# Expert up-projection with the weights stationary and the tokens streamed

## The diff under test

In the way up the two operands change places: a block of 128 x 128 of the expert's weights is stationary and the tile's 128 tokens are streamed, 16 matmuls of 128 columns in place of 4 of 512. The result is hidden x tokens, which is what the way down takes as its stationary operand, so the two transposes, VectorE's copy behind them and their semaphores go. The up-projection's results take four PSUM banks in a ring in place of two (the other two were the transposes').

```diff
-        HE = bank[2:4]
-        HT = [bank[4], bank[7]]
+        HE = [bank[2], bank[3], bank[4], bank[7]]
...
             def silu(i, r):
                 act.wait_ge(up_done, i + 1)
-                nc.scalar.activation(ge_sb[:, r, :], HE[r][:, 0:HID], ACT.Silu).then_inc(ge_ready, 1)
+                if i >= 2:
+                    act.wait_ge(he_ready, i - 1)
+                nc.scalar.activation(ge_sb[:, r, :], HE[i % len(HE)][:, 0:HID], ACT.Silu).then_inc(ge_ready, 1)
...
             def gated(i, r):
                 dve.wait_ge(ge_ready, i + 1)
-                nc.vector.tensor_tensor(he_sb[:, r, :], ge_sb[:, r, :], HE[r][:, HID:2 * HID],
+                if i >= 2:
+                    dve.wait_ge(down_done, i - 1)
+                nc.vector.tensor_tensor(he_sb[:, r, :], ge_sb[:, r, :], HE[i % len(HE)][:, HID:2 * HID],
                                         ALU.mult).then_inc(he_ready, 1)
-
-            def het_out(i, r):
-                dve.wait_ge(htr_done, i + 1)
-                nc.vector.tensor_copy(het_sb[:, r, :], HT[r][:, 0:HID // 2].bitcast(BF16)).then_inc(het_ready, 1)
...
             def up(i, r):
                 pe.wait_ge(xet_in[i % RING], 16 * (i // RING + 1))
-                if i >= 2:
-                    pe.wait_ge(he_ready, i - 1)
-                for c in range(NC):
-                    mm = nc.tensor.matmul(HE[r][:, :], xet_sb[:, i % RING, c, :],
-                                          w13_sb[:, bass.ds(experts[i], 1), c, :], start=(c == 0), stop=(c == NC - 1))
+                if i >= len(HE):
+                    pe.wait_ge(he_ready, i - len(HE) + 1)
+                for n in range(2 * HC):
+                    cols = slice(n * P, (n + 1) * P)
+                    for c in range(NC):
+                        mm = nc.tensor.matmul(HE[i % len(HE)][:, cols], w13_sb[:, bass.ds(experts[i], 1), c, cols],
+                                              xet_sb[:, i % RING, c, :], start=(c == 0), stop=(c == NC - 1))
                 mm.then_inc(up_done, 1)
 
-            def h_turn(i, r):
-                pe.wait_ge(he_ready, i + 1)
-                for m in range(HC):
-                    mm = nc.tensor.transpose(HT[r][:, m * P // 2:(m + 1) * P // 2].bitcast(BF16),
-                                             he_sb[:, r, m * P:(m + 1) * P], ident_b[:, :])
-                mm.then_inc(htr_done, 1)
+            def down(i, r):
+                pe.wait_ge(he_ready, i + 1)
...
-                    mm = nc.tensor.matmul(YE[r][:, :], het_sb[:, r, m * P:(m + 1) * P],
+                    mm = nc.tensor.matmul(YE[r][:, :], he_sb[:, r, m * P:(m + 1) * P],
                                           w2_sb[:, bass.ds(experts[i], 1), m, :], start=(m == 0), stop=(m == HC - 1))
...
-                if i < TILES:
-                    h_turn(i, i % 2)
```

More of the change, by code:

```diff
@@ L153, in build @@
         he_sb = sb("he_sb", [P, 2, HID], BF16)
-        het_sb = sb("het_sb", [P, 2, HID], BF16)
+        het_place = sb("het_place", [P, 2, HID], BF16)
         late0 = sb("late0", [P, 1024])
@@ L233, in build @@
         ye_out = [sem(f"ye_out{i}") for i in range(YRING)]
-        up_done, ge_ready, he_ready, htr_done, het_ready, down_done = (
-            sem(n) for n in ("up_done", "ge_ready", "he_ready", "htr_done", "het_ready", "down_done"))
+        up_done, ge_ready, he_ready, down_done = (
+            sem(n) for n in ("up_done", "ge_ready", "he_ready", "down_done"))
         ye_ready = [sem(f"ye_ready{i}") for i in range(2)]
@@ L879, in _ @@
                     gated(i + 1, (i + 1) % 2)
-                het_out(i, i % 2)
                 if i % NOS == NOS - 1 or i == TILES - 1:
@@ L1118, in up @@
                 pe.wait_ge(xet_in[i % RING], 16 * (i // RING + 1))
-                if i >= 2:
-                    pe.wait_ge(he_ready, i - 1)
-                for c in range(NC):
-                    mm = nc.tensor.matmul(HE[r][:, :], xet_sb[:, i % RING, c, :],
-                                          w13_sb[:, bass.ds(experts[i], 1), c, :], start=(c == 0), stop=(c == NC - 1))
+                if i >= len(HE):
[5 more added lines that the diff above has]
+                                              xet_sb[:, i % RING, c, :], start=(c == 0), stop=(c == NC - 1))
                 mm.then_inc(up_done, 1)
-            def h_turn(i, r):
+            def down(i, r):
                 pe.wait_ge(he_ready, i + 1)
-                for m in range(HC):
-                    mm = nc.tensor.transpose(HT[r][:, m * P // 2:(m + 1) * P // 2].bitcast(BF16),
-                                             he_sb[:, r, m * P:(m + 1) * P], ident_b[:, :])
-                mm.then_inc(htr_done, 1)
-            def down(i, r):
-                pe.wait_ge(het_ready, i + 1)
                 if i >= 2:
```

## The computation

```python
xb = routed.astype(bf16)                     # 4096 (token, expert) rows, scaled by the gate
for e in range(8):
    h = silu(xb @ w1e.T) * (xb @ w3e.T)      # way up: 512 -> 2 x 256
    oe = (h @ w2e.T)                         # way down: 256 -> 512
    out_r += where(expert_ids == e, oe, 0)
hs = silu(xt @ shared_w1.T) * (xt @ shared_w3.T)
out = hs @ shared_w2.T
out = out.at[token_idx].add(out_r)
```

## The kernel as it stood

| what | before |
|---|---|
| the time, median of 3 | 279.39 us |
| the profiled execution's own time, and its span | 277.92 us, 276.2 us |
| mean granted TensorE clock, share of full | 0.992 |
| PE busy, PEld busy | 246.1 us, 147.3 us |
| DVE, ACT, POOL busy | 170.5, 96.8, 143.1 us |
| L1129, transpose of 128 columns, one record | 219 ns |
| L1122 and L1138, matmul of 512 columns, one record | 379 and 380 ns |

### Profiler output for the unedited kernel

The page is one execution under the profiler, slowest core; times in us unless marked ns, Lnnn a source line. Parts: engine busy times, 40 slices in busy tenths (PEclk is TensorE's granted clock), DMA queues, the critical chain, the costliest instruction groups (busy, mean ns, idle before and its releaser), DMA issues.

```text
span 276.2 us, 3972 instructions
## 1 busy us (share of the span) xinstructions
PE 246.1 (89%) x1115; PEld 147.3 (53%) x1115; DVE 170.5 (62%) x442; ACT 96.8 (35%) x190; POOL 143.1 (52%) x183
## 2 busy tenths in 40 slices
PE   7889698989688999694799997599999999999992
PEld 2334584657355769453558884245454456744440
DVE  0366899855978388856527710376767663156765
ACT  2295215532674253331646110254444532100000
POOL 3049992993277799871854710056777677100000
PEclk9999999999999999998999999999999999999999
DMA  4950960598029800996120735769999940499434
GB/s 116 344 189 26 353 118 1 172 267 171 0 74 230 218 23 9 252 198 198 61 103 18 259 85 95 85 126 195 175 187 173 203 143 24 128 345 323 155 115 152
DMA packets 52084, 42.19 MB, mean 153 GB/s; under 512 B 30302, under 2 KB 42079, under 8 KB 52064
## 3 DMA queue, kind: packets, MB, share of 16 engines
q1 hardware_dynamic: 35808, 26.70, 33.6%
q0 software_dynamic: 9808, 14.95, 24.4%
q10 hardware_dynamic: 6448, 0.29, 2.4%
HBM read 29.14 MB, written 14.88 MB: 159 GB/s over the span
## 4 chain that ended last, share of the span: by engine, by line
PE 55%; POOL 15%; DVE 9%; DMA 9%; issue 5%; ACT 4%; ACTq 2%; SPq 0%; DVEq 0%; POOLq 0%
PE bank L1122 11%; PE bank L1090 10%; PE bank L1138 6%; POOL rows_x L409 5%; PE bank L1071 5%; DMA x_sb<-x_dram 5%; PE bank L1073 5%; PE bank L1072 5%; PE bank L906 3%; POOL xtl_sb L419 3%; DMA rows_x<-xs_sb,slot_i 3%; DVE stat L637 2%; PE bank L930 2%; PE bank L918 2%; PE bank L1129 2%
## 5 line engine op out<-in xcount | busy, mean ns | idle before, releaser
L456 POOL DMA_INDIRECT pairs_y<-ye_sb,dest_i x39 | 38.4, 985 | 37.4 <-DVE dest_i L858 28.1
L1122 PE MATMUL bank<-w_sb,xs_sb 128*128 x156 | 39.9, 379 | 0.5 <-issue 0.5
L409 POOL DMA_INDIRECT rows_x<-xs_sb,slot_i x32 | 31.7, 992 | 10.3 <-issue 8.9
L994 PE MATMUL bank<-ptl_sb,xth_sb 128*128 128x512 f32 (+1 forms) x72 | 28.7, 398 | 2.7 <-DVE x_sb L751 2.1
L1090 PE MATMUL bank<-sw_sb,sh_all 128*128 128x512 f32 x64 | 29.9, 592 | 0.0
L863 DVE TENSOR_TENSOR he_sb<-ge_sb,bank 128x256 bf16<-128x256 f32 x39 | 16.3, 421 | 21.0 <-ACT ge_sb L592 20.7
L996 PE MATMUL bank<-pth_sb,xtl_sb 128*128 128x512 f32 (+1 forms) x72 | 26.5, 368 | 0.0
L995 PE MATMUL bank<-pth_sb,xth_sb 128*128 128x512 f32 (+1 forms) x72 | 26.4, 367 | 0.0
L592 ACT ACTIVATE ge_sb<-bank 128x256 f32<-128x256 f32 x39 | 14.8, 383 | 32.2 <-PE bank L1122 23.8
L1138 PE MATMUL bank<-w_sb,het_sb 128*128 x78 | 23.3, 380 | 1.1 <-DVE het_sb L868 1.1
L419 POOL TENSOR_TENSOR xtl_sb<-xt_sb,xth_sb 128x512 fp32r<-128x512 f32 x16 | 20.2, 1277 | 2.5 <-ACT xth_sb L535 2.5
(11 more groups left out here) (175 smaller groups left out, 498.5 us busy)
## 6 DMA issues: line engine op xcount, KB each, us to landing
x_sb<-x_dram SPq DMA_DIRECT2D x4, 1024.0 KB, 8.0
xt_sb<-x_t_dram SPq DMA_DIRECT2D x4, 1024.0 KB, 5.4
w_sb<-w_t_dram POOLq DMA_DIRECT2D x8, 512.0 KB, 10.9
w_sb<-pairs_y SPq DMA_DIRECT2D x16, 256.0 KB, 5.9
out_dram<-x_sb SPq DMA_DIRECT2D x16, 256.0 KB, 2.0
ctx_sb<-ctx_t_dram SPq DMA_DIRECT2D x4, 512.0 KB, 5.4
w_sb<-w_t_dram POOLq DMA_DIRECT2D x8, 256.0 KB, 11.8
rows_x<-wqk_sb SPq DMA_DIRECT2D x8, 136.0 KB
```

Of the source, the lines that this page charges most:

```text
L409: pool.indirect_dma_start(out=rows_x, out_offset=bass.IndirectOffsetOnAxis(ap=slot_i[:, k, b * T + t:b * T + t + 1], axis=0), in_=rows_sb[ ...
L456: pool.indirect_dma_start(out=pairs_y, out_offset=bass.IndirectOffsetOnAxis(ap=dest_i[:, i:i + 1], axis=0), in_=ye_sb[:, i % YRING, :], in ...
L994: nc.tensor.matmul(O[t % 2][:, m], xth_sb[:, c, cols], ptl_sb[:, c, m], start=(c == 0), stop=False)
L1122: mm = nc.tensor.matmul(HE[r][:, :], xet_sb[:, i % RING, c, :], w13_sb[:, bass.ds(experts[i], 1), c, :], start=(c == 0), stop=(c == NC - 1))
```

## On the chip

Run time went up by 13.8%.

| what | after |
|---|---|
| the time, median of 4 | 318.5 us (317.29 to 319.29); before 279.73 in the same comparison |
| ratio | 1.138, 95% interval 1.1325 to 1.1437 |
| the profiled execution's own time, and its span | 319.29 us, 317.6 us |
| mean granted TensorE clock, share of full | 0.981 |
| PE busy, PEld busy | 286.3 us, 187.4 us |

The kernel is slower by 38.8 us. Nearly all of it lies in the experts' tiles. In the two profiled executions the first up matmul starts at 171.2 us (169.8 before) and the last way down at 273.0 us (231.7 before), so this stretch went from 61.9 to 101.8 us, 39.9 us more. What follows it takes 44.6 us to the end of the span (44.5 before).

What follows compares the result with a forecast made beforehand. TensorE's streaming bounds the tiles before, register-operation issue after: 0.82 us more per tile, 32 us over 39, less 3 to 4 us absorbed, so 279.4 + 28.5 = 308 us, between 292 and 320 us.

Steps and rivals of the forecast that it cites:

- a falling clock: Rival on TensorE's clock: it falls while the array waits for issue, giving up to 320 us; no separate chance given.
- Reading the cost of a pair from the old trace: Down's loads after a wait: 0.12 us apart with a register operation, against 0.01 us for the transposes' without.
- Hidden before, exposed after: Expert tiles: 0.74 us of issue hid behind 1.41 us of streaming; after, 2.23 us of issue bounds 1.35 us of streaming.
- The strongest way to the other side: Rival on TensorE's issue: 0.12 us is first-issue latency after a wait, streaming stays the bound, 277 us; no separate chance given.
- the issue time of a tile: TensorE's sequencer, each expert tile after the change: 18 x 0.124 = 2.23 us, 0.82 us more per tile, 32 us over 39.
- The 3 to 4 us taken in at the ends: TensorE's stalls among first tiles and shared expert's pieces among the last absorb some 3 to 4 us of added issue.
- The small gain from streaming: Expert tiles, by streaming alone: 0.02 to 0.1 us less per tile, 1 to 4 us over 39 tiles.

## Afterwards

### Why the prediction was right, and where it was off

The change was forecast to cost 28.5 us (308 us, range 292 to 320), since TensorE would be bound by issuing a register operation ahead of each of 16 short matmuls; it cost 38.8 us (318.5 us). The mechanism was right and the size too small. The time lies only just inside the range, and the upper end of the range had been given to a falling clock, which did not happen in the stretch that counts. That the range was wide enough is in part luck.

**The cause.** The way up went from 4 to 16 matmuls per tile, and each has a weight address that depends on the expert's number, so each has a register operation on TensorE's sequencer: 624 for 156. A pair of operation and matmul takes 0.12 us to issue, while the array streams 128 columns in 0.056 us. A tile of 18 such pairs is bound by issue and takes 2.57 us on average, for 1.41. The number that shows it: with the address computed once per tile and used by all 16 register-addressed matmuls, the kernel took 275.8 us, with as many matmuls and as many weight loads (15 of the 16 weight blocks were left out of the product). With experts fixed in the program, so without the up's operations, it took 274.2 us; with the operation on half of the up, 281.5 us.

**Reading the cost of a pair from the old trace: right.** The forecast took 0.124 us from two loads of the way down after a wait, where two loads without the operation were 0.01 us apart. In the changed kernel most loads of the up start 0.124 us apart. With the operation on only half of the up a tile took 1.55 us. That the operation's record is only 46 ns long misleads: pairs follow each other at 0.12 us.

**Hidden before, exposed after: right.** In the kernel before, 6 pairs with 0.74 us of issue hid behind 1.41 us of streaming: with fixed experts in its up, so 4 operations fewer in a tile, it took 280.3 us (ratio 1.001, 0.9967 to 1.0052), and a tile 1.41 us.

**The strongest way to the other side**, that operations in a row cost little over their 46 ns and the time is 277 us: it did not happen, the spacing of 0.12 us or more holds over all 16 matmuls.

**The mis-sized term: the issue time of a tile, put at 18 x 0.124 = 2.23 us.** It measured 2.57 us, the mean over 26 tiles. The pairs themselves were priced right; two things were missing from the sum.

- The four waits of a tile, two ahead of the up and two ahead of the way down, cost issue time even when they are long met. Where two of them stand, the loads start 0.23 us apart in place of 0.12 us. Four more met waits made a tile 2.80 us long and the kernel 328.3 us, so some 0.06 us each. The four together come to 0.21 to 0.23 us of the missing 0.34 us.
- The other 0.1 us or so lies inside the up, where about two gaps in each tile are 0.15 to 0.28 us long, for a mean of 0.131 us. What lengthens these gaps no run shows.

Over 39 tiles the missing 0.34 us come to 13 us. That the forecast was off by only some 10 us is due to the next term.

**The 3 to 4 us taken in at the ends: right in kind, too low.** 39 x (2.57 - 1.41) is 45 us, and the stretch of the tiles grew by 39.9 us, so about 5 us were taken in. Some 4 of them lie in the first five tiles, which took 11.7 us for 10.1, 1.6 us more, where 5 x 1.16 = 5.8 us more of issue were to be paid.

**The small gain from streaming: right in sign, somewhat low.** 1 to 4 us were forecast if streaming stayed the bound. The changed kernel with fixed experts was 2.0% faster than the kernel before (ratio 0.980, 0.9726 to 0.988, some 5.5 us). A tile of 1.33 for 1.41 us gives 39 x 0.08 = 3 us of it. The stretch of the tiles was 5.1 us shorter, from 170.6 to 227.4 us for 169.8 to 231.7, so about 2 us more are left. They lie in the first tiles: the sixth up began 7.6 us after the first, against 10.1 us before. There the old kernel's TensorE waited for VectorE once ahead of its transposes and once behind them (2.6 and 1.1 us). The kernel before with fixed experts kept the slow start (10.6 us), so it isn't the fixed addresses that shorten it; which of the waits it is was not run by itself.

**Weight loads as the bound: ruled out.** With fixed experts, 16 matmuls of 128 columns, each with its own bf16 weight load of 98 ns, started 0.056 us apart, so loads of 128 columns hide behind streams of 128 columns. The Trainium skill, page "TensorE: Matmul & The Clock Gate", gives two figures for this. Its section "Back-to-back issue gap" has a sustained 81 ns per matmul of 128 columns with its load; the trace doesn't bear that out here. Its section "Wait — 56ns, not 53.3ns?" has 55.6 ns for 128 columns and 215.7 ns for 512; the trace agrees with both, at 0.056 and 0.215 us.

**The clock.** One rival was a clock that falls while the array waits for issue. The granted clock stood at full speed in every 10 us stretch from 180 to 290 us, though by the fixed-expert spacing the array had, by estimate, only 1.33 us of streaming in each 2.57 us. So it didn't come true where the time was lost. The clock was at half only in the first tiles, from 176 to 178 us, and partly so in the 2 us on either side; no run shows why. There 15 matmuls fell into 2 us, against 16 in 2 us at full clock: the bound isn't in the array.

### What to carry to other kernels

Count instructions that need a new run-time address, not only columns: on TensorE each cost 0.12 us of issue here, so a matmul of 512 columns (0.215 us) hides it and one of 128 columns (0.056 us) does not. If the operand picked at run time is to be cut small, let several matmuls share one computed address, or keep it as the long streamed operand. Before a change that trades few long instructions for many short ones, add up the issue time per iteration, met waits at some 0.06 us included, and compare it with the streaming time. And take the mean over many iterations: the first one looked at here was among the shortest (2.49 us for a mean of 2.57).

### What the runs showed of the hardware that was not expected

- A met wait on TensorE costs some 0.06 us when issue is the bound (2.80 for 2.57 us per tile with four more).
- A register operation of 46 ns with its matmul takes 0.12 us of issue, but 16 matmuls that use one computed register address start 0.056 us apart, like matmuls with fixed addresses.
- It makes no difference whether the register addresses the stationary or the streamed operand (2.57 us per tile in both cases).
- Between pairs there is now and then a longer gap, 0.15 to 0.28 us in place of 0.124 us, about twice in a tile of 18 pairs; it stays open why.
- PE showed 95 to 98% busy in nearly every stretch of a stage that was bound by issue, since the records of short matmuls overlap (227 ns long, 0.12 us apart). Only the spacing of starts shows the bound.
